# Attention and convolution fused with a selective scan: another order of slots in the iterations that run no scan

**Profiler page.** The page is one execution under the profiler, slowest core; times in us unless marked ns, Lnnn a source line. Parts: engine busy times, 40 slices in busy tenths (PEclk is TensorE's granted clock), DMA queues, the critical chain, the costliest instruction groups (busy, mean ns, idle before and its releaser), DMA issues.

```text
span 2078.9 us, 38343 instructions
## 1 busy us (share of the span) xinstructions
PE 1912.2 (92%) x14628; PEld 1297.3 (62%) x14628; DVE 1646.4 (79%) x2787; ACT 1101.5 (53%) x2392; POOL 584.4 (28%) x502
## 2 busy tenths in 40 slices
PE   6888878889999999999999999999999997699998
PEld 4778777776666676666666666766666664233332
DVE  3465655669889988888888998888888888688885
ACT  3333443346666666655566666565566665433332
POOL 0122221223233233333322323333232222233322
PEclk9999988999999999999999999999999999899999
DMA  7011111147677767777767777767776777876773
GB/s 289 21 42 51 34 32 32 51 119 207 182 193 203 193 189 195 194 196 195 190 183 193 203 192 191 194 189 197 197 188 183 182 203 199 203 178 174 183 185 90
DMA packets 120006, 338.64 MB, mean 163 GB/s; under 512 B 26368, under 2 KB 27392, under 8 KB 118928
## 3 DMA queue, kind: packets, MB, share of 16 engines
q1 hardware_dynamic: 119824, 336.19, 60.1%
HBM read 301.80 MB, written 34.34 MB: 162 GB/s over the span
## 4 chain that ended last, share of the span: by engine, by line
PE 60%; DVE 17%; ACT 9%; issue 9%; DMA 3%; POOL 1%; SPq 0%; DVEq 0%; ACTq 0%; POOLq 0%
PE pi L932 19%; PE pa L932 10%; PE pa L1104 9%; DVE ring L722 7%; PE pa L939 5%; PE py L1036 5%; DVE xc L803 4%; ACT prob L556 3%; PE ps L925 2%; ACT xc L575 2%; DMA x_o<-x_d 2%; PE pi L1092 2%; PE ps L980 2%; PE ps L957 2%; DVE prob_t L779 2%
## 5 line engine op out<-in xcount | busy, mean ns | idle before, releaser
L722 DVE CUSTOM_DVE_ANT_0 ring<-ring,xb,top 128x1024 f32<-128x1024 f32 x448 | 631.7, 1410 | 23.6 <-ACT xb L524 12.2
L524 ACT ACTIVATE xb<-xb,bq 128x1024 f32<-128x1024 f32 x448 | 509.5, 1145 | 140.8 <-DMA xb<-xn_d 139.3
L427 POOL TENSOR_TENSOR prob<-prob,rinv 128x512 f32<-128x512 f32 x128 | 134.1, 1051 | 580.3 <-DVE rinv L765 580.3
L932 PE MATMUL pi<-xn_t,w 128*128 128x128 f32 x2048 | 260.4, 289 | 28.8 <-DVE xn_t L750 25.3
L1036 PE MATMUL py<-ring,c_bd 128*32 128x512 f32 x2048 | 253.8, 614 | 31.0 <-DVE ring L722 31.0
L932 PEld LDWEIGHTS pi<-xn_t,w 128*128 128x128 f32 x2048 | 255.2, 205 | 43.1 <-DVE xn_t L750 28.7
L803 DVE SCALAR_TENSOR_TENSOR xc<-xr,cvec,xc 128x128 f32<-128x128 f32 x768 | 257.7, 402 | 0.6 <-ACT xc L575 0.5
L1104 PE MATMUL pa<-w_out,z_t 128*128 128x512 f32 x512 | 239.4, 609 | 0.7 <-ACT z_t L528 0.7
L556 ACT ACTIVATE prob<-ps,nmax 128x128 f32<-128x128 f32 x512 | 177.7, 356 | 2.3 <-DVE nmax L759 2.3
L1104 PEld LDWEIGHTS pa<-w_out,z_t 128*128 128x128 f32 x512 | 92.2, 191 | 114.7 <-issue 113.6
L1036 PEld LDWEIGHTS py<-ring,c_bd 128*32 128x32 f32 x2048 | 54.5, 111 | 166.4 <-issue 126.0
(11 more groups left out here) (146 smaller groups left out, 2931.3 us busy)
## 6 DMA issues: line engine op xcount, KB each, us to landing
xb<-xn_d SPq DMA_DIRECT2D x448, 512.0 KB, 5.0
xn_d<-xn_tok SPq DMA_DIRECT2D x128, 128.0 KB
zb<-xn_d SPq DMA_DIRECT2D x32, 512.0 KB, 5.4
x_tok<-in_x SPq DMA_DIRECT2D x32, 256.0 KB, 2.8
s_res<-in_cond SPq DMA_DIRECT2D x32, 256.0 KB, 3.6
s_res<-in_x_t SPq DMA_DIRECT2D x32, 256.0 KB, 6.9
x_d<-thg SPq DMA_DIRECT2D x128, 64.0 KB
x_o<-x_d SPq DMA_DIRECT2D x32, 256.0 KB, 4.6
```

What stands on the lines that cost most here:

```text
L427: nc.gpsimd.tensor_tensor(prob[:, j], prob[:, j], rinv[:, 4 * j:4 * j + 4, None].to_broadcast([P, 4, T]), ALU.mult).then_inc(s_pr, 1)
L524: nc.scalar.activation(xb[buf][:], xb[buf][:], ACT.Copy, scale=bq[e % 2][:, s:s + 1]).then_inc(s_u, 1)
L722: nc.vector._custom_dve(bass.dve_ops.TENSOR_ADD_SAT, out=ring[:, entry(j, s), :], in0=ring[:, entry(j, s - 1), :], in1=u, s0=top[par][:, s ...
L932: last = nc.tensor.matmul(bank[BANK[name]][:, P * m:P * m + P], weights[:, k, col + P * m:col + P * m + P], src[:, k, :], start=(k == 0), ...
```

**Starting point.**

- median of three runs (lowest to highest): 2080.84 us (2079.61 to 2084.1)
- profiled execution: time, span: 2080.71 us, 2078.9 us
- TensorE matmul / weight load busy: 1912.2 us (92%) / 1297.3 us (62%)
- VectorE busy: 1646.4 us (79%)
- ScalarE busy: 1101.5 us (53%)
- GpSimd busy: 584.4 us (28%)
- granted TensorE clock, mean: 0.977

**Reference program.**

```python
# attention, s1 and s2 from the condition; *_dc are demodulation factors
x = layernorm(x * s1)
q, k = heads(x @ q_w.T * q_dc), heads(x @ k_w.T * k_dc)
skip = x @ v_w.T * v_dc * s2;  v = heads(skip)          # 16 heads of 32
out = softmax(q @ k.T * 32**-0.5) @ v
x1 = x_in + out @ w_w.T * w_dc + skip @ u_w.T * u_dc
# scan block
xr, gate = split(x1 @ W_in.T);  xr = xr + t_emb
xn = layernorm(silu(causal_conv4(xr) + b)) * ln_g + ln_b  # 1024 channels
Bm, Cm, dt = split(xn @ W_xproj.T)
Ad = 1 + 0.01 * tanh(dt @ W_dt.T + b_dt) * A;  Bd = Bm * min(norm(xn), 1)
h = clip(h * Ad + Bd * xn, -10, 10);  y = Cm . h          # 128 steps in order
out = x1 + ((y + D * xn) * silu(gate)) @ W_out.T
```

**Modification.** Only in iterations without a scan: the four score products come a slot earlier, between the first quarter of the product xr0 and its other three; all four maxima are taken in one slot, and each exponential comes a slot earlier or stays; the first two probability groups are turned before v is, not after; VectorE scales the turned v ahead of the product with the tanh; the convolved channels are turned after the product w, and the projection parts and layer-norm statistics with them; w is added to x1 at the end of the same iteration instead of at the start of the next, and the copy of the turned normalised x comes at the end of the iteration before. Iterations with a scan keep their slots, but VectorE's scaling of v stands ahead of the reciprocal in its slot there.

```diff
...
     return BANK_TAIL[name] if n + LAG[name] >= TAIL else BANK[name]
+
+
+def normalised(s, i):
+
+    return ({5: (0, 1), 7: (2,), 8: (3,)} if early(i) else {6: (0,), 7: (1,), 8: (2,), 10: (3,)}).get(s, ())
...
             def attention(s, n):
-                at = (6, 7, 8, 9) if early(n + L_ATT) else (6, 7, 8, 10)
-                if s in at:
-                    nm = at.index(s)
+                for nm in normalised(s, n + L_ATT):
                     j = SOFTMAX[nm]
+            def xn_copy(n):
+                if n:
+                    act.wait_ge(*filled("u", n - 1))
+                kept("xnT", n, flat(xn_t[:]), bank["ps1"][:])
+
             def turned_b(e):
...
             def attention(s, n):
-                if s == 0:
-                    if n:
-                        act.wait_ge(*filled("u", n - 1))
-                    kept("xnT", n, flat(xn_t[:]), bank["ps1"][:])
+                if s == 0 and not early(n + L_ATT):
+                    xn_copy(n)
                 if s == 3:
...
                     v_copy(n)
-                for nm in {5: (0,), 6: (1,), 7: (2, 3)}.get(s, ()) if early(n + L_ATT) else {5: (0,), 6: (1,), 7: (2,), 9: (3,)}.get(s, ()):
+                for nm in {4: (0,), 5: (1,), 6: (2,), 7: (3,)}.get(s, ()) if early(n + L_ATT) else {5: (0,), 6: (1,), 7: (2,), 9: (3,)}.get(s, ()):
                     j = SOFTMAX[nm]
...
             def inner(s, m):
-                if s == 3:
+                if s == (2 if early(m + L_INN) else 3):
                     if m > L_SCAN - L_INN:
...
                     kept("x1T", m, x1_tok[:], bank["ps3"][:])
-                if s in (4, 8):
-                    hh = s // 4 - 1
+                if s in ((5, 8) if early(m + L_INN) else (4, 8)):
+                    hh = s // 8
                     if hh == 0 and m:
...
                     nc.scalar.activation(th[:], xc[:, 4 * hh:4 * hh + 4], ACT.Tanh, scale=0.5).then_inc(s_th, 1)
-                if s == 13:
+                if s == (14 if early(m + L_INN) else 13):
                     if m:
...
                         gates(s, i - L_SCAN)
+                    if s == 14 and active(i, L_LN) and early(i - L_LN + L_ATT):
+                        xn_copy(i - L_LN)
                     if active(i, L_ATT):
...
                     scaled("q", n, q_t[:], QK)
-                if s in (5, 6):
-                    for nm in (2 * s - 10, 2 * s - 9):
+                if s in ((4,) if early(n + L_ATT) else (5, 6)):
+                    for nm in range(4) if s == 4 else (2 * s - 10, 2 * s - 9):
                         j = SOFTMAX[nm]
...
                                                 negate=True).then_inc(s_mx, 1)
-                at = (6, 7, 8, 9) if early(n + L_ATT) else (6, 7, 8, 10)
-                if s in at:
-                    j = SOFTMAX[at.index(s)]
+                if s == (8 if early(n + L_ATT) else 9):
+                    scaled("vT", n, vs_t[:], VF)
+                for nm in normalised(s, n + L_ATT):
+                    j = SOFTMAX[nm]
                     dve.wait_ge(*emptied(f"s{j}", n))
                     nc.vector.reciprocal(rinv[:, 4 * j:4 * j + 4], rsum[:, 4 * j:4 * j + 4]).then_inc(s_ri, 1)
-                if s == 9:
-                    scaled("vT", n, vs_t[:], VF)
                 if s == 11:
...
                     scaled("pv", n, o_t[:], VF)
+                if s == 14 and early(n + L_ATT):
+                    w_sum(n)
+
+            def w_sum(n):
+                dve.wait_ge(*filled("w", n))
+                dve.wait_ge(*emptied("u", n))
+                for k in range(HM):
+                    last = nc.vector.scalar_tensor_tensor(
+                        out=x1_t[:, k, :], in0=chunks(bank["pi"][:])[:, k, :], scalar=table[:, n, WF + k:WF + k + 1],
+                        in1=x1_t[:, k, :], op0=ALU.mult, op1=ALU.add)
+                last.then_inc(free["pi"], 1)
             def inner(s, m):
-                if s == 0:
-                    dve.wait_ge(*filled("w", m))
-                    dve.wait_ge(*emptied("u", m))
-                    for k in range(HM):
-                        last = nc.vector.scalar_tensor_tensor(
-                            out=x1_t[:, k, :], in0=chunks(bank["pi"][:])[:, k, :], scalar=table[:, m, WF + k:WF + k + 1],
-                            in1=x1_t[:, k, :], op0=ALU.mult, op1=ALU.add)
-                    last.then_inc(free["pi"], 1)
+                if s == 0 and not early(m + L_ATT):
+                    w_sum(m)
                 if s in (4, 6):
...
                                                    in1=xc[:, 4 * hh:4 * hh + 4], op0=ALU.add, op1=ALU.mult).then_inc(s_sl, 1)
-                if s in (13, 14):
-                    hh = s - 13
+                for hh in {14: (0, 1)}.get(s, ()) if early(m + L_INN) else {13: (0,), 14: (1,)}.get(s, ()):
                     dve.wait_ge(*emptied(f"c{hh}", m))
-            def by_channel(name, n, weights, col, src):
-                begin(name, n)
-                for m in range(4):
+            def by_channel(name, n, weights, col, src, parts=range(4)):
+                if 0 in parts:
+                    begin(name, n)
+                for m in parts:
                     for k in range(HM):
...
                                                 src[:, k, :], start=(k == 0), stop=(k == HM - 1))
-                last.then_inc(full[home(name, n)], 1)
+                if 3 in parts:
+                    last.then_inc(full[home(name, n)], 1)
...
                     by_channel("k", n, w5[:, 1], 0, xn_t)
-                if s == 4:
+                if s == (3 if early(n + L_ATT) else 4):
                     pe.wait_ge(*emptied("q", n))
...
                     by_token("v", n, xn_t, w5[:, 2], 0)
-                if s == 8:
+                if s == (9 if early(n + L_ATT) else 8):
                     pe.wait_ge(*emptied("v", n))
...
                     by_channel("u", n, w5[:, 4], 0, vs_t)
-                for nm in {9: (0, 1), 11: (2, 3)}.get(s, ()) if early(n + L_ATT) else range(4) if s == 11 else ():
+                for nm in {8: (0, 1), 11: (2, 3)}.get(s, ()) if early(n + L_ATT) else range(4) if s == 11 else ():
                     j = SOFTMAX[nm]
...
             def inner(s, m):
-                if s == 2:
+                ahead = early(m + L_INN)
+                if s == (1 if ahead else 2):
                     pe.wait_ge(*emptied("w", m))
                     transposes("x1T", m, lambda j: x1_t[:, j, :])
-                if s == 3:
+                if s == 2 and ahead:
                     if m == 0:
                         pe.wait_ge(s_win, 16)
-                    by_channel("xr0", m, w_in, 0, x1_t)
+                    by_channel("xr0", m, w_in, 0, x1_t, parts=(0,))
+                if s == 3:
+                    by_channel("xr0", m, w_in, 0, x1_t, parts=(1, 2, 3) if ahead else range(4))
                 if s == 5:
                     by_channel("xr1", m, w_in, H, x1_t)
-                if s == 12:
+                if s == (15 if ahead else 12):
                     for hh in range(2):
...
                         transposes(f"c{hh}", m, lambda j: xc[:, 4 * hh + j, :])
-                if s == 14:
+                if s == (15 if ahead else 14):
```

**Estimate beforehand.** TensorE was taken to bound the ten attention iterations without a scan. Per iteration 8.9 us of waits and low clock became 1.2 + 4.7 + 1.4 + 0.5 = 7.8; 1.1 us times ten gave 2070 us, range 2050 to 2086.

**Effect.** About level: a run takes 0.27% less time than it did.

| | before | after |
|---|---|---|
| median, 19 runs each on the same chips | 2085.02 us | 2079.25 us |
| lowest to highest | 2077.93 to 2090.25 us | 2073.7 to 2085.63 us |
| profiled execution: time, span | 2080.71, 2078.9 us | 2079.25, 2077.5 us |
| first step of the scan starts (trace) | 452.8 us | 444.7 us |

The ratio is 0.9973, 95% interval 0.9962 to 0.9984: 5.8 us faster, about half of the 11 us forecast. The gain stands ahead of the scan, whose first step starts 8.1 us earlier in the trace. From that step to the end the seven traces of this study take 1626.1 to 1635.1 us, and the profiled execution of the kernel before was itself among its faster ones (2080.71 against a median of 2085.02 us), so single spans can't be set against each other here.

What follows compares the result with a forecast made beforehand.

Steps and rivals of the forecast that it cites:

- of 5.4 us of waits for v, 1.2 us are left: TensorE's waits per iteration for ScalarE's copy of v, 2.6 us, and VectorE's scaled v, 2.8 us, shrink to 1.2 us.
- the wait for the copies grows from 1.0 to 4.7 us, by the convolution steps: Ahead of pv, TensorE waits 4.7 us, not 1.0, for u's addition and two copies behind VectorE's 3.66 us of convolution.
- the channels behind w add 1.4 us of small waits: Behind w, evacuations of the turned channels and the small projection add about 1.4 us of TensorE waits per iteration.
- a term of its own: Under w, the long wait lowers the clock, likeliest by about 0.5 of the 2.5 us lost to low clock before.
- u's slow stretch costs about 2.5 us in every iteration before: The u product, behind waits for v, takes 6.58 or 5.48 us against w's 3.57; lower clock costs about 2.5 us.
- times ten: The 1.1 us won per iteration was taken for all ten attention iterations without a scan, giving 11 us.

**Why the prediction was only half right.**

The direction was right, and so was the account of what moves: u starts early and runs at the full clock, VectorE's convolution steps then hold u's addition and the copies of the probabilities, and the time comes back as a wait ahead of pv. The gain was put at 11 us, from 2081 to 2070, and 5.8 us was measured, from 2085.02 to 2079.25: of the 9 us between forecast and measured time, 4 are the kernel before, whose median over 19 runs is that much above the 2080.84 us of the first three.

**The main cause of the measured outcome.** The change is two gains and one loss that nearly cancel. With the convolved channels put back ahead of pv, their copies, statistics and projection parts with them, and all else kept, the kernel took 2049.4 us, ratio 0.9831: scaling v ahead of the tanh product, scores and exponentials earlier and the rest bring 1.7%, about 34 us. Turning the channels behind w gives 1.4% of it back, about 30 us, and does so again (1.43%) in the kernel whose scaling stands behind the tanh. What is left is 0.27%. The reason shows in one iteration of each kernel: pv can't start until VectorE is through with the convolution, u's addition and two copies, 4.5 us behind u's end in both kernels. With the channels ahead, 1.2 us of that is filled, the wait is 2.4 us, and the clock granted behind it is 1.00; with the channels behind w the wait is 3.6 us, the clock 0.50, pv takes 1.94 us instead of 1.08, and the channels stand at the end with two waits of their own, 0.31 and 0.46 us. The iteration is 41.2 us instead of 37.5: 2.0 us are waits, 1.6 us low clock.

Where an iteration's time lies, from the timelines of TensorE (low clock: what a group took over its own time at the full clock; each column from one iteration):

| us in one iteration | before, longer | before, shorter | after | after, channels ahead of pv | after, channels ahead, scaling late |
|---|---|---|---|---|---|
| waits | 2.56 + 2.25 + 1.03 = 5.8 | 2.56 + 3.29 + 1.03 = 6.9 | 0.80 + 0.78 + 3.62 + 0.31 + 0.46 = 6.0 | 0.80 + 0.78 + 2.42 = 4.0 | 0.80 + 3.64 + 1.04 = 5.5 |
| low clock | 0.26 + 0.87 + 2.72 = 3.9 | 1.63 | 0.86 + 0.46 + 0.27 = 1.6 | 0 | 1.63 |
| iteration | 43.2 | 42.1 | 41.2 | 37.5 | 40.7 |
| rest, the work | 33.5 | 33.6 | 33.6 | 33.5 | 33.6 |

The work is 33.5 to 33.6 us in all of them. Over the two kinds of iteration before, the waits fell from 6.4 to 6.0 us and the low clock from 2.7 to 1.6: TensorE waits nearly as long after the change as before it, and most of what the change won in an iteration is clock.

**Step: of 5.4 us of waits for v, 1.2 us are left.** 0.80 + 0.78 = 1.6 us. About right.

**Step: the wait for the copies grows from 1.0 to 4.7 us, by the convolution steps.** It grew to 3.7 us (29.5/8). The cause is shown: with 8 of the 12 steps cut to 8 tokens, they took 1.0 us less and the wait was 1.0 us less, 2.6 us. The size was 1.0 us too high.

**Step: the channels behind w add 1.4 us of small waits.** 0.31 + 0.46 = 0.8 us. The prediction did count that the channels no longer fill part of the wait ahead of pv (1.17 us). What the lower clock behind that wait costs was a term of its own, 0.5 us in the likeliest case, and measured 1.6 us; with the channels ahead of pv it was 0 from the fourth iteration on.

**Step: u's slow stretch costs about 2.5 us in every iteration before.** It cost 1.6 and 2.7 us by turns, 2.2 on average. In the longer iterations the turned v (0.86 instead of 0.60 us) and two turned probability groups (1.91 instead of 1.04 us) ran slowly as well, which was left out; with them the low clock cost 2.7 us on average. The errors of these steps go against each other, and that is luck: waits and low clock were to fall from 8.9 to 7.8 us an iteration and fell from 9.1 to 7.6. So 1.1 us was forecast, and 1.5 us was won in iterations 3 to 8 (256.2 less 247.3 us, divided by six).

**The step that failed: times ten.** The prediction multiplied the gain of one iteration, 1.1 us, by all ten iterations with attention and got 11 us. Only six win. Start of one q product to the next, from the traces:

| iteration | 2 | 3 | 4 | 5 | 6 | 7 | 8 | 9 | 10 |
|---|---|---|---|---|---|---|---|---|---|
| before, us | 39.9 | 42.1 | 43.5 | 42.1 | 43.2 | 42.2 | 43.2 | 42.1 | 43.7 |
| after, us | 40.5 | 41.3 | 41.3 | 41.3 | 41.2 | 41.1 | 41.0 | 42.6 | 43.7 |

Iterations 3 to 8 win 8.9 us together, 2 and 9 lose 1.2 us, 1 and 10 change nothing; what was forecast as ten times 1.1 us is 7.7 us. Iteration 1 wins nothing, as the next q starts at 71.0 us before and at 70.9 after. In iteration 2 no scan coefficients are made yet, so ScalarE isn't held by them, and the wait for v's copy was only 0.7 us where 2.6 us was assumed; the new wait ahead of pv is there in full. TensorE's waits from 66 to 112 us, before and then after:

```profile
PE ps L925 <- ACT v_tok L528: 0.7, 1, 0.7
```

```profile
PE ps L993 <- DVE prob_t L786: 4.1, 1, 4.1
```

In iteration 9 the low clock lasted longer, 3.0 us of loss instead of 1.6: pv and the turning of x took 1.94 and 1.12 us as in the sixth, but w 5.42 instead of 4.01. In iteration 10 pv ran in 1.08 and w in 5.06 us, and then q waits 1.68 us for ScalarE's copy of the turned x, which stands behind the scan's first work there (the timeline of the changed kernel):

```profile
392.99 5.42 PE L944 MATMUL pi<-q_t,w 128*128 128x128 f32 x32
...
445.07 2.16 PE L944 MATMUL pa<-xn_t,w 128*128 128x128 f32 x17 [1.68 <-ACT xn_t L531]
```

Together the scan starts 8.1 us earlier, 444.7 against 452.8 us. The medians say 5.8 us, with an interval of about 3.3 to 7.9 us; what lies between stays open. From the scan's first step on, the two traces of kernels built on the one before took 1626.1 and 1627.6 us, the five of kernels built on the changed one 1631.8 to 1635.1, nearly all of the difference in the last 270 us. Those two executions were 4 us below the medians of their kernels, which would account for most of it; a small cost of the change behind the scan's start is not excluded.

**On the clock.** In the longer iterations before the change the granted clock was 0.50 behind the wait of 2.56 us for v's copy and 0.56 over the u product behind the next wait of 2.25 us; in the sixth iteration after the change it was 0.50 behind the wait of 3.62 us and 1.00 over u behind the wait of 0.78 us. The Trainium skill says in "TensorE: Matmul & The Clock Gate", Part 1, that the default state is throttled and that activity releases it. The trace agrees, with 0.50 for pv behind the long wait and 1.00 for u behind the short one. But the length of the wait alone did not decide. The same wait of 2.56 us had a clock of 1.00 behind it in the shorter iterations before (219.1 to 220.5 us). With the channels put back ahead of pv, the wait of 2.42 us had 0.51 behind it in the third iteration and 1.00 in the seventh. In iteration 2 of the changed kernel pv ran at 1.00 behind a wait of 4.1 us and only w, behind it, was slow (0.72 over 103.5 to 108.4 us). So behind which wait the clock is low is read from these traces; why the clock falls behind one and not another stays open.

**What stays open.** Only the scaling and the channels were taken apart, and the channels only together with their copies, statistics and projection parts. Among the rest (earlier scores, maxima and exponentials, two groups turned ahead of v, w added at the end of the iteration) no single part was tried. Alone, the scaling brought 0.43% and the rest, with the channels ahead, 0.56%; together 1.69%, more than the sum. The waits show how: with only one of them, a wait is left ahead of u, 2.6 us for v's copy with the scaling alone and 3.6 us for the scaled v with the rest alone, and in most iterations something behind it runs slowly.

**What to carry to other kernels.**

Price a wait by what runs behind it as well: split an iteration into work, waits and what low clock added, look behind which waits the clock is low, and do so for several iterations. Work that may stand anywhere belongs into the longest wait that is sure to remain, here ahead of pv, not behind the product that ends the iteration; a change of several parts should have that part undone alone before the whole is judged. Before a gain per iteration is multiplied, read the first and the last iterations by themselves, since half-filled pipelines wait for other things.

**What the runs showed that had not been expected.**

The length of an iteration with the same program alternates: the kernel before takes 42.1 to 42.2 and 43.2 to 43.7 us by turns, with u at 5.5 or 6.6 us, while with the scaling early and the channels ahead of pv an iteration takes 39.3 and 38.9 us at first and 37.5 us from the fourth to the ninth; the third has the same waits as these, with the clock low behind one of them. Two reorderings that bring 9 and 11.4 us alone (2074.9 us with the scaling alone, 2072.8 us with the rest and the channels ahead) bring 34 us together (2049.4 us). And TensorE's waits of an iteration summed to nearly the same before and after, 6.4 us on average and 6.0, while the iteration was 1.5 us shorter.
